# Block weights split during the attention stage: rounding on ScalarE, subtraction on VectorE, one piece at a time at twelve spread slots

### What is the reference?

```python
h = _L0_tok_ref(x, Wq, Wk)                                   # token layers
h = h + _L0_attn_ref(_layernorm(h), wq, wk, wv, wo, bq, ...)  # attention stage: here
h = h + _L0_ffn_ref(_layernorm(h), ln1_w, ln2_w, wq, wk, wv, wo, ...)  # block: uses the split weights
...
scores = jnp.where(causal, einsum('bhgqd,bhkd->bhgqk', q, k) * scale, -inf)
out = einsum('bhgqk,bhkd->bhgqd', softmax(scores), v)
```

### What was edited?

ScalarE rounds a piece at the end of the slot in which it is due, and VectorE subtracts it at the end of the next slot. The twelve slots are spread over the 64 instead of lying at three places of each tile. GpSimd no longer touches the pieces.

```diff
-    BLK = (7, 10, 15)
+    BLK = (2, 8, 13, 18, 24, 29, 34, 40, 45, 50, 56, 61)
...
         def piece_at(s):
-            j, h = divmod(s, HQ)
-            return j * len(BLK) + BLK.index(h) if j < QT and h in BLK else None
+            return BLK.index(s) if s in BLK else None
...
@@ gpsimd
             def slot(s):
-                if (i := piece_at(s)) is not None:
-                    blk.lower(pool, i)
                 if (j := tile_at(s, INVERT)) is not None:
...
@@ scalar, end of slot(s)
                     act.copy(O_h[:].rearrange("p g n -> p (g n)"), O_n[:]).then_inc(o_hi, 1)
+                if (i := piece_at(s)) is not None:
+                    blk.upper(act, i)
...
@@ vector, slot(s)
-                if (i := piece_at(s)) is not None:
-                    blk.upper(dve, i)
+                if (i := piece_at(s - 1)) is not None:
+                    blk.lower(dve, i)
...
-    def upper(self, dve, i):
-        dve.wait_ge(self.loaded[i // 2], 16)
-        dve.tensor_copy(self.piece(self.W_h, i), self.piece(self.W_in, i)).then_inc(self.hi, 1)
-
-    def lower(self, pool, i):
-        pool.wait_ge(self.hi, i + 1)
-        pool.tensor_tensor(self.piece(self.W_l, i), self.piece(self.W_in, i), self.piece(self.W_h, i).bitcast(F32), ALU.subtract).then_inc(self.lo, 1)
+    def upper(self, act, i):
+        act.wait_ge(self.loaded[i // 2], 16)
+        act.copy(self.piece(self.W_h, i), self.piece(self.W_in, i)).then_inc(self.hi, 1)
+
+    def lower(self, dve, i):
+        dve.wait_ge(self.hi, i + 1)
+        dve.tensor_tensor(self.piece(self.W_l, i), self.piece(self.W_in, i), self.piece(self.W_h, i).bitcast(F32), ALU.subtract).then_inc(self.lo, 1)
```

### Where does the old version spend its time?

One profiled execution on the slowest core, in us unless ns is written; L12 is line 12 of the kernel. 1 busy time (PEld: TensorE's weight loads), 2 busy tenths in 40 slices (PEclk: granted clock), 3 DMA queues, 4 the chain that ended last, 5 costly groups with the idle time before them and its releaser, 6 DMA issues. The chain is left out here.

```text
span 433.5 us, 7398 instructions; the slowest of 8 cores (429.8 to 433.5 us)
## 1 busy us (share of the span) xinstructions
PE 373.6 (86%) x2476; PEld 316.4 (73%) x2476; DVE 271.3 (63%) x683; ACT 234.3 (54%) x572; POOL 170.3 (39%) x131
## 2 busy tenths in 40 slices
PE   1899999884848779878799998679999989999996
PEld 0788889773727568656577777569888878999995
DVE  2565656654484766987878486779988733544424
ACT  2376866431455747786644344379878543644510
POOL 0265945200034433533411033135433360798750
PEclk9999999998867999999999999979999999999999
DMA  5940000001970003100012000069300431985001
GB/s 125 273 155 2 2 2 0 2 0 28 298 259 2 2 0 63 25 3 0 2 38 97 2 1 2 0 169 272 124 2 0 145 100 50 278 282 170 2 0 48
DMA packets 24773, 32.71 MB, mean 75 GB/s; under 512 B 4640, under 2 KB 15008, under 8 KB 24608
## 3 DMA queue, kind: packets, MB, share of 16 engines
q1 hardware_dynamic: 24208, 31.71, 24.3%
q10 hardware_dynamic: 528, 0.52, 0.5%
HBM read 31.71 MB, written 0.52 MB: 74 GB/s over the span
## 5 line engine op out<-in xcount | busy, mean ns | idle before, releaser
L787 DVE CUSTOM_DVE_ANT_0 at_Pr<-at_S_bank,all_mask 128x128 f32<-128x128 f32 (+3 forms) x64 | 30.7, 487 | 25.5 <-PE at_S_bank L629 25.5
L961 POOL TENSOR_TENSOR bw_W_l<-bw_W_in,bw_W_h 128x1024 fp32r<-128x1024 f32 x12 | 28.5, 2376 | 41.2 <-DVE bw_W_h L957 41.2
L1439 POOL TENSOR_SCALAR ba_Pr<-ba_Pr,ba_rden 128x256 f32<-128x256 f32 (+1 forms) x32 | 26.9, 839 | 42.8 <-DVE ba_rden L1597 42.8
L732 ACT ACTIVATE at_Pr<-at_Pr,at_least 128x128 f32<-128x128 f32 (+3 forms) x64 | 36.0, 563 | 9.6 <-DVE at_least L787 9.2
L172 POOL TENSOR_TENSOR tok_E_l<-all_H,tok_E_h 128x512 fp32r<-128x512 f32 x16 | 20.8, 1301 | 42.5 <-ACT tok_E_h L302 21.4
L635 PE MATMUL at_T_bank<-all_ident,at_Pr 128*128 128x128 f32 x160 | 28.9, 281 | 1.0 <-DVE at_PT L793 0.6
L1529 ACT ACTIVATE ba_Pr<-ba_Pr,ba_least 128x256 f32<-128x256 f32 (+1 forms) x32 | 19.7, 617 | 13.5 <-DVE ba_least L1587 13.2
L1710 POOL TENSOR_TENSOR bw_W_l<-bw_W_in,bw_W_h 128x2048 fp32r<-128x2048 f32 x4 | 18.4, 4612 | 20.1 <-ACT bw_W_h L1700 20.1
L629 PE MATMUL at_S_bank<-at_K_s,at_Q_s 128*128 128x128 f32 (+3 forms) x64 | 24.5, 394 | 1.7 <-DVE at_least L787 1.6
L73 PE MATMUL ft_Q_bank<-tok_W_h,tok_ET_l 128*128 128x256 f32 x64 | 20.7, 323 | 3.4 <-DVE tok_W_l L386 2.1
L635 PEld LDWEIGHTS at_T_bank<-all_ident,at_Pr 128*128 128x128 f32 x160 | 20.2, 142 | 4.6 <-issue 1.4
(11 more groups left out here) (343 smaller groups left out, 1377.8 us busy)
## 6 DMA issues: line engine op xcount, KB each, us to landing
bw_W_in<-in_blk_w SPq DMA_DIRECT2D x6, 1024.0 KB, 14.7
bw_W_in<-in_blk_wo SPq DMA_DIRECT2D x8, 512.0 KB, 10.4
ew_W_in<-in_wg SPq DMA_DIRECT2D x4, 512.0 KB, 7.8
ew_W_in<-in_wu SPq DMA_DIRECT2D x4, 512.0 KB, 8.8
ew_Wd_in<-in_wd SPq DMA_DIRECT2D x4, 512.0 KB, 10.8
bw_W_in<-in_wg SPq DMA_DIRECT2D x4, 512.0 KB, 4.7
bw_W_in<-in_wu SPq DMA_DIRECT2D x4, 512.0 KB, 5.8
bw_W_in<-in_wd SPq DMA_DIRECT2D x4, 512.0 KB, 6.8
```

Source lines behind the costliest of these rows:

```text
L732: act.activation(Pr[s % NP][:, 0:n], Pr[s % NP][:, 0:n], ACT.Exp, bias=least[:, one], scale=-1.0, accum_out=den[:, j % 2, h:h + 1])\
L787: dve.tensor_tensor_reduce(out=Pr[s % NP][:, 0:n], in0=S_bank[s % 2][:, 0:n], in1=mask[:, SEQ - n:SEQ], scale=-SCALE, scalar=-MASKED, op0= ...
L961: pool.tensor_tensor(self.piece(self.W_l, i), self.piece(self.W_in, i), self.piece(self.W_h, i).bitcast(F32), ALU.subtract).then_inc(self. ...
L1439: pool.tensor_scalar(Pr[w % NP][:, 0:n], Pr[w % NP][:, 0:n], rden[:, one], 1.0, ALU.mult, ALU.mult).then_inc(p_norm, 1)
```

### What were the times without the change?

| | |
|---|---|
| measured time, median of 3 | 437.53 us |
| profiled execution's own time, and its span on core 6 | 435.26 us, 433.5 us |
| span of the eight cores | 429.8 to 433.5 us |
| busy over the span: PE, DVE, ACT, POOL | 373.6, 271.3, 234.3, 170.3 us |
| stretch of the attention stage, 118 to 218 us: PE, DVE, ACT, POOL busy | 78.27, 74.11, 65.82, 39.20 us |
| granted TensorE clock, 118 to 128, 128 to 138, 138 to 148 us | 0.74, 0.57, 1.00 |
| L957, VectorE rounds a piece, 12 times | median 685 ns, at most 1170 ns |
| L961, GpSimd subtracts a piece, 12 times | 28.5 us in all, 2376 ns each |

### What happened to the run time?

The kernel now needs 1.3% more time.

The kernel became slower: 444.78 us, the median of 5 runs (443.4 to 459.4), against 438.9 us for the kernel before (437.41 to 440.94). The ratio is 1.0128, with a 95% interval of 1.007 to 1.0186.

What follows compares the result with a forecast made beforehand. In the attention stage TensorE was taken as busiest, 78 of 100 us, VectorE close behind at 74. From 437.5 us, 4.6 us of gains and 3.5 us of costs gave 436.4 us, range 432.6 to 440.4.

Steps and rivals of the forecast that it cites:

- Prices of the instructions: Per piece: VectorE loses 0.69 us of rounding and gains a 1.22 us subtraction; ScalarE gains a cast of about 1.05 us.
- Gains: Attention stage: 0.8 us before the long wait, 0.6 next tile's rounding, up to 2.2 reciprocals, 1 clock; 4.6 us in all.
- The splitting that had taken 2.81 us: VectorE's splitting at 124.58 us, ahead of the centred-tile wait: 1.6 us longer than its twin beside a GpSimd piece, counted as gain.
- TensorE's long wait for the centred tile: TensorE's long idle time in the attention stage, 5.8 us in one go, followed by a clock of 0.57 for ten microseconds.
- the 0.8 us forecast: Net gain ahead of the centred-tile wait: 1.6 us splitting and 0.6 us rounding, against 1.4 us for slot 3's subtraction.
- the first subtraction: VectorE's subtraction in slot 3, ahead of the centred-tile chain, with a short wait for ScalarE: a cost of 1.4 us.
- the wait for the widened reciprocals: Widening of the reciprocals no longer stands behind a piece: a gain of up to 2.2 us.
- Clock: TensorE's shorter gap at the centred tile might cost less clock: 1 us allowed as gain.
- a chain that holds VectorE up to 1.2 us per piece: ScalarE's exponential and cast, then VectorE's subtraction; score waits absorb most, leaving 0.35 us on ten pieces, 3.5 us cost.
- The way to the other side: Third and fourth tile: held-up subtractions stall masking and TensorE by 0.8 us on ten pieces, 8 us less 4.6, ending at 441.
- the forecast's own fear: Held-up subtractions stall VectorE's masking, and TensorE with it, in the third and fourth tile: 0.8 us on ten pieces.

### Why was the prediction wrong?

The main cause: six of ScalarE's twelve 1.03 us roundings were put at the end of slots right in front of the copies by which ScalarE empties the one bank in which TensorE turns tiles, heads and reciprocals. TensorE's waits for these copies rose from 1.9 to 6.3 us, and the attention stage ended about 4 us later on the median core, 5 us on core 0. The kernel took 1.28% more (444.78 us against 438.9). With the rounding given back to VectorE, all else as changed, the ratio to the kernel before was 1.000; with ScalarE still rounding, but 8 of the 12 roundings one or two slots earlier, it was 0.996. Both take away VectorE's wait for the roundings as well; but with the subtraction on GpSimd, where VectorE has no such wait, ScalarE's roundings instead of VectorE's in the same slots still took the ratio from 1.0064 to 1.0237.

Not all of the 4 us are the waits themselves. On the two cores that spent no more time at TensorE's lower clock level than before (17.1 us between 115 and 225 us), the stage took 1.4 us longer from the first mask on (112.9 to 114.3 us); on the other six, with 20.4 us, 3.9 to 4.9 us longer. The waits for copies are nearly the same on all eight (6.1 to 6.3 us), so the rest comes with the clock; no run separates the two.

- The prediction was 436.4 us with a range of 432.6 to 440.4. The measured time lies above the range. It gave slower a chance of 0.27.
- Prices of the instructions: right. ScalarE's rounding was put at 1.05 us and took 1.03, VectorE's subtraction at 1.22 and took 1.22.
- Gains, put at 4.6 us: those in the waits came. The splitting that had taken 2.81 us beside a GpSimd piece took 1.23; TensorE's long wait for the centred tile fell from 5.8 to 3.9 us and the first tile came out 0.2 us ahead, less than the 0.8 us forecast (the first subtraction, put at 1.4 us with its wait, took 1.22 us after a wait of 1.42); the wait for the widened reciprocals fell from 2.2 to 0.3 us. By the runs, the subtraction on VectorE instead of GpSimd was worth 0.6% with VectorE rounding (1.0064 to 1.0000) and 1.1% with ScalarE rounding (1.0237 to 1.0128), both in the changed slots.
- Clock: 1 us was allowed as a gain for a shorter dip of TensorE's clock. It did not come, and this term has the wrong sign: six cores spent 20.4 us of the stage at the lower clock level, where before it was 17.1 us or less. In the ten microseconds from 125 us on core 0 the granted clock was 0.50 before and 0.52 after. And a new dip came after the new waits: 188 to 198 us, 0.83 on core 0, where before it was 1.00. Core 2, with the same waits, kept 1.00 there and passed through the units 44 to 48 in 5.2 us, core 0 in 6.2; in the kernel before core 0 took 4.2 us.
- The step that failed is the cost: "a chain that holds VectorE up to 1.2 us per piece", of which 0.35 us would be left on ten pieces, 3.5 us. ScalarE's 12.4 us of new work was priced only through VectorE. The prediction asked who waits for the rounding, but not what else stands behind it in ScalarE's queue. The answer was in the trace before: TensorE already waited 1.3 us for the copy of the reciprocals and 0.6 us for one of the queries, so these copies had no slack. The six casts in front of them are 6.2 us, and TensorE's waits grew by 4.4 us. At the copy of the reciprocals in slot 51 its idle time went from 0.58 to 2.35 us.
- The hand-over to VectorE exists, 3.9 us of waits; in slot 62 a wait of 0.60 us and the subtraction of 1.23 us delayed the last mask by 1.8 us. The loss did not need it, by the two kernels that subtract on GpSimd. Its share in the change stays open: subtracting two slots after the rounding took the wait away and made the kernel slower still (1.0228), but held up other work of VectorE.
- The way to the other side, 441 us by stalled masks in the last two tiles, had the right place (the lag grows from 0.7 us at unit 32 to 6.6 at unit 63) and mostly the wrong mechanism: the waits for masks grew by 1.3 us only. It also counted ten pieces where six lie in these tiles, and its 441 us lies outside the range given.
- The slots themselves were not priced. With the engines as before, the new slots alone cost 0.64%; with the new engines and the old slots the loss was 0.89% instead of 1.28%, with intervals that overlap. There the forecast's own fear was nearer: the waits for masks grew from 1.3 to 3.8 us, those for the copies from 1.9 to 3.3.

By the Trainium skill, page "Perfetto Trace Analysis", section "Optimizing Scalar/DVE Operations", work may be offloaded to ScalarE if VectorE is saturated. VectorE was busy for 74 of 100 us here, and the place of the casts decided: the same twelve on ScalarE gave 1.0128 and, 8 of them earlier, 0.9961 (0.9929 to 0.9992), where VectorE doing them gave 1.0000 (0.997 to 1.0029). A gain by the move itself is not clear of the noise.

Not settled: why single cores lost clock late in the kernel, far behind the change. In the profiled execution of the change core 4, with a granted clock of 0.84 from 348 to 396 us, ended 6.5 us behind core 0, with 1.00. The time is that of the slowest core, so some of the 5.6 us may be this.

### What carries over to other kernels?

When work moves to another engine of an interleaved pipeline, look up what stands directly behind its new place in that engine's queue and who waits for it; ScalarE's busy share of 66% said nothing on that. The evacuation of a bank that exists once, for which TensorE already waits a little, has no slack: here six casts of 1.03 us in front of such copies gave 4.4 us of waits. And gaps can be followed by a lower clock, which adds to the cost: the six cores where it was lower for longer took 116.5 to 116.9 us for the stage, the other two 114.3. Put filler work behind such copies, not ahead: here a shift of eight casts by one or two slots was worth 1.7%, VectorE's shorter wait for them included.

### What did the runs show of the hardware?

- Two kinds of VectorE's instructions with SBUF inputs were held until about the end of a GpSimd instruction that had begun before them: a 0.49 us centring took 2.54 us, begun 0.08 us after a GpSimd piece of 2.34 us; a 1.22 us splitting took 2.81 us, begun 0.62 us after a piece of 2.35 us. No wait shows in the profile, only a longer duration.
- For the same 128x1024 block from SBUF to SBUF: VectorE's cast 0.69 us, ScalarE's 1.03 us, VectorE's subtraction 1.22 us, GpSimd's 2.37 us.
- Small gaps of TensorE can cost more than themselves, when its clock falls after them, and they do not do it on every core. Behind the same gap of 1.51 us core 0 was granted 0.83 over ten microseconds and core 2 1.00. The mean granted clock over 100 us of the stage was 0.90 with the change (core 4) and 0.83 with the subtraction two slots later (core 0), and that kernel's stage ended 5.2 us later still.
